# Where layer 0 branches on further expert passes: after its last planned pass, or at that pass's sixth step

**Profile.** One profiled execution on the slowest core, in us unless ns is written; L12 is line 12 of the kernel. 1 busy time (PEld: TensorE's weight loads), 2 busy tenths in 40 slices (PEclk: granted clock), 3 DMA queues, 4 the chain that ended last, 5 costly groups with the idle time before them and its releaser, 6 DMA issues.

```text
span 658.5 us, 19983 instructions
## 1 busy us (share of the span) xinstructions
PE 603.8 (92%) x7713; PEld 468.6 (71%) x7713; DVE 512.6 (78%) x1183; ACT 337.2 (51%) x628; POOL 113.8 (17%) x207
## 2 busy tenths in 40 slices
PE   6999999989779998989998699999988999999975
PEld 3646999975469988989986344444445898899973
DVE  6698999966789999999983585455566988969863
ACT  3542000013257887988873452223033988879871
POOL 2000000000152034323141100000003032325330
PEclk8999999998999998999999799999998999999998
DMA  8903000000669999999814930000023796969834
GB/s 292 340 1 130 3 2 3 2 4 1 223 256 334 325 326 308 325 336 328 302 20 112 379 137 0 1 0 1 1 96 143 238 345 191 367 171 378 246 106 144
DMA packets 34473, 113.90 MB, mean 173 GB/s; under 512 B 5032, under 2 KB 5624, under 8 KB 34240
## 3 DMA queue, kind: packets, MB, share of 16 engines
q1 hardware_dynamic: 29616, 107.20, 45.0%
q0 software_dynamic: 2400, 4.05, 4.2%
q10 hardware_dynamic: 2352, 1.23, 0.8%
HBM read 104.22 MB, written 8.24 MB: 171 GB/s over the span
## 4 chain that ended last, share of the span: by engine, by line
PE 64%; DVE 16%; issue 8%; ACT 6%; DMA 3%; POOL 1%; POOLq 0%; SPq 0%; ACTq 0%; DVEq 0%
PE pb L1857 11%; PE pb L1858 11%; PE pb L1859 11%; PE pb L1987 9%; DVE r_split L1180 8%; PE pb L2125 4%; ACT r_split L873 3%; PE pb L1877 3%; PE pb L1980 2%; PE pb L1981 2%; PE pb L2158 2%; PE pb L2160 2%; PE pb L2159 2%; DMA x_dram<-r_work,rows_i 1%; DVE r_work L1666 1%
## 5 line engine op out<-in xcount | busy, mean ns | idle before, releaser
L1857 PE MATMUL pb<-r_work,r_split 128*128 128x144 f16 (+9 forms) x800 | 143.7, 223 | 14.1 <-DVE r_work L1679 4.7
L1180 DVE SCALAR_TENSOR_TENSOR r_split<-r_stage,r_split 128x1024 f16<-128x1024 f32 (+1 forms) x104 | 142.5, 1384 | 15.9 <-ACT r_split L873 15.2
L1859 PE MATMUL pb<-r_work,r_split 128*128 128x144 f16 (+9 forms) x800 | 143.8, 224 | 0.0
L1858 PE MATMUL pb<-r_work,r_split 128*128 128x144 f16 (+9 forms) x800 | 143.8, 224 | 0.0
L873 ACT ACTIVATE r_split<-r_stage 128x1024 f16<-128x1024 f32 (+1 forms) x104 | 121.8, 1188 | 13.9 <-PE pb L2160 12.2
L2158 PE MATMUL pb<-r_work,r_split 128*128 128x64 f16 (+9 forms) x544 | 98.8, 223 | 5.1 <-DVE r_work L1666 2.4
L2159 PE MATMUL pb<-r_work,r_split 128*128 128x64 f16 (+9 forms) x544 | 98.8, 223 | 0.0
L2160 PE MATMUL pb<-r_work,r_split 128*128 128x64 f16 (+9 forms) x544 | 98.8, 223 | 0.0
L1857 PEld LDWEIGHTS pb<-r_work,r_split 128*128 128x128 f16 x800 | 78.1, 99 | 19.3 <-issue 8.7
L1987 PE MATMUL pb<-r_work 128*128 128x256 f16 x512 | 84.5, 274 | 1.0 <-issue 1.0
L1980 PE MATMUL pb<-r_work 128*128 128x64 f16 x512 | 83.9, 193 | 0.1
(11 more groups left out here) (303 smaller groups left out, 1244.7 us busy)
## 6 DMA issues: line engine op xcount, KB each, us to landing
r_stage<-in_chunks SPq DMA_DIRECT2D x72, 512.0 KB, 5.6
r_stage<-in_chunks SPq DMA_DIRECT2D x32, 768.0 KB, 5.8
r_gnn<-in_chunks SPq DMA_DIRECT2D x32, 768.0 KB, 7.1
r_gnn<-in_cheb_lin SPq DMA_DIRECT2D x3, 1024.0 KB, 9.0
x_dram<-x_sb SPq DMA_DIRECT2D x12, 256.0 KB, 6.4
r_split<-in_cheb_lin SPq DMA_DIRECT2D x3, 1024.0 KB, 16.2
x_sb<-x_dram SPq DMA_DIRECT2D x8, 256.0 KB, 4.2
x_sb<-in_x SPq DMA_DIRECT2D x4, 256.0 KB, 3.6
```

The costliest lines, as they stand in the source:

```text
L1180: V.scalar_tensor_tensor(x.lo(g), x.stage(g), W_SCALE, x.hi(g), ALU.mult, ALU.subtract)\
L1857: MM(o, sh, mh, start=start, stop=False)
L1858: MM(o, sh, ml, start=False, stop=False)
L1859: return MM(o, sl, mh, start=False, stop=stop)
```

**Starting point.**

| what | us |
|---|---|
| three timed executions | 659.85, 661.36, 661.51 |
| median | 661.36 |
| span of the profiled execution (no other time is given for it) | 658.5 |
| TensorE matmuls busy | 603.8 (92%) |
| VectorE busy | 512.6 (78%) |
| ScalarE busy | 337.2 (51%) |
| "issue" in the chain that ended last | 8% |

**Reference program.**

```python
x = x + _L0_gnn_ref(_layernorm(x), ...)
x = x + _L0_ffn_ref(_layernorm(x)[None], ...)[0]      # layer 0: top 2 of 8 experts
x = x + _L1_gnn_ref(_layernorm(x), ...)               # the Chebyshev stage
x = x + _L1_ffn_ref(_layernorm(x)[None], ...)[0]      # layer 1

# inside _L0_ffn_ref, for each expert:
gu = x @ Wgu + bgu
gate, up = jnp.split(gu, 2, axis=-1)
out = ((up + 1.0) * quick_gelu(gate)) @ Wd + bd
acc = acc + out * w_e[:, None]
```

**Patch.** In layer 0 the last planned pass now runs its first five steps ahead of the branch and its last three in each arm, on TensorE, VectorE and ScalarE. For layer 0 the condition is turned round: the arm with the further passes comes first in the code, and the planned arm second, with the Chebyshev stage right behind it. Layer 1 keeps its branch and its order. GpSimd and SyncE are not changed. The same instructions are executed for `n` = 0, apart from the branches.

```diff
@@ -375,6 +375,7 @@
         out_done = sem("out_done")
 
         ex = []
+        FORK = 5
 
         class Expert:
 
@@ -386,6 +387,7 @@
                 self.plan = PLAN[f]
                 self.base = len(self.plan)
                 self.chunks = self.base * J
+                self.branch_at = FORK if f == 0 else J
                 self.most = max([S] + [n for _, _, n in self.plan])
                 self.raws, self.ring = (8, 8) if f == 0 else (6, 12)
                 g = f"f{f}_"
@@ -1049,10 +1051,11 @@
             def experts(f):
                 x = ex[f]
                 gathered_hi(x, 0, 0)
+                end = x.base - 1
                 for e in range(x.base):
                     if x.final(e):
                         n = count_more(f, act)
-                    for j in range(J):
+                    for j in range(x.branch_at if x.final(e) else J):
                         expert_step(x, e, j, e % 2, e == 0)
 
                 def body(e, par):
@@ -1068,15 +1071,31 @@
                         nc.scalar.activation(back_hi[0:m, s, :], pb[4 + s][0:m, :], ACT.Identity,
                                              scale=back_share[0:m, s:s + 1]).then_inc(back_hi_ready, 1)
 
-                with act.If(n < 1):
-                    finish(x.base - 1)
-                with act.Else():
+                def planned_end():
+                    for j in range(x.branch_at, J):
+                        expert_step(x, end, j, end % 2)
+                    finish(end)
+
+                def more_end():
+                    for j in range(x.branch_at, J):
+                        expert_step(x, end, j, end % 2)
                     act.wait_ge(more_ready[f], 1)
                     for c in range(AHEAD):
                         weight_hi_more(x, x.base, c)
                     gathered_hi(x, x.base, x.base % 2)
                     further(act, x, n, body)
                     finish(n + (x.base - 1))
+
+                if f == 0:
+                    with act.If(n > 0):
+                        more_end()
+                    with act.Else():
+                        planned_end()
+                else:
+                    with act.If(n < 1):
+                        planned_end()
+                    with act.Else():
+                        more_end()
                 return n + (x.base - 1)
 
             def cheb_part_hi(n):
...
@@ -2236,13 +2273,29 @@
                                               stop=s == 1, skip_group_check=True)
                                 last.then_inc(back_psum, 1)
 
-                with pe.If(n < 1):
-                    finish(x.base - 1)
-                with pe.Else():
+                def planned_end():
+                    for j in range(x.branch_at, J):
+                        step(x, end, j, end % 2)
+                    finish(end)
+
+                def more_end():
+                    for j in range(x.branch_at, J):
+                        step(x, end, j, end % 2)
                     banks_read()
                     gather(x, x.base)
                     further(pe, x, n, body)
                     finish(n + (x.base - 1))
+
+                if f == 0:
+                    with pe.If(n > 0):
+                        more_end()
+                    with pe.Else():
+                        planned_end()
+                else:
+                    with pe.If(n < 1):
+                        planned_end()
+                    with pe.Else():
+                        more_end()
 
             keep_busy(1, 12)
             transpose_x(1)
```

More of the change, by code:

```diff
@@ L1729, in finish @@
                                                back_hi[0:m, s, :], ALU.mult, ALU.subtract).then_inc(back_lo_ready, 1)
-                with dve.If(n < 1):
-                    finish(x.base - 1)
-                with dve.Else():
+                def planned_end():
+                    for j in range(x.branch_at, J):
+                        expert_step(x, end, j, end % 2)
+                    finish(end)
+                def more_end():
+                    for j in range(x.branch_at, J):
+                        expert_step(x, end, j, end % 2)
                     list_codes(f)
@@ L1748, in experts @@
                     finish(n + (x.base - 1))
+                if f == 0:
+                    with dve.If(n > 0):
+                        more_end()
+                    with dve.Else():
+                        planned_end()
+                else:
+                    with dve.If(n < 1):
+                        planned_end()
+                    with dve.Else():
+                        more_end()
             def add_back(f, t):
```

**Effect.** Run time stayed within half a per cent, down by 0.33%.

The changed kernel takes 657.84 us (median of 20 executions, 655.85 to 661.68), the kernel before 659.92 us (20 executions, 656.88 to 663.63). The ratio is 0.9967, with a 95% interval of 0.9952 to 0.9981: faster by about 2.1 us.

The account below looks back on a forecast made before the run. Behind layer 0 VectorE was taken to set the transposes' start, and at the sixth step TensorE had no slack. From 661.4 us, minus 4.0 for the removed jump, plus 2.2 for the added one: 659.6 us, range 657.2 to 662.0.

Parts of the forecast that it names:

- the two jumps: Layer 0: the far jump removed at its end, worth about 4.0 us, and one added at the sixth step, costing 2.2.
- Removing the jump behind layer 0: Planned arm runs straight into the Chebyshev stage: parallel stalls of VectorE (4.00 us) and TensorE (3.81) go, about 4.0 once.
- The new jump at the sixth step: Last pass of layer 0: TensorE's stall delays everything behind it, 2.2 us, 1 to 4 possible; VectorE's stall is hidden.
- The clock and the filler don't add to it: Behind layer 0: they add nothing to the sum, since VectorE's normed x sets when TensorE's transposes start.
- The strongest way to a slower kernel: Late fetching keeps half of the 4.0 us stop, and TensorE's new stall is 3.8 us: 663.2 us in all.

**Why the forecast time was met, and its reasons were not.**

The main cause of the measured gain (657.84 us against 659.92, ratio 0.9967) is that the code behind the branch lies elsewhere. The change copies three steps into the arm that never runs, and so shifts all later code. The kernel before with such dead steps added, and the same instructions executed, took 657.77 us, ratio 0.9938 (0.9910 to 0.9967). With the arms in the new order but the branch still behind the eighth step, so that no steps are copied, the kernel took 661.68 us, ratio 1.0015 (0.9988 to 1.0043): no gain.

The forecast was 659.6 us, 1.8 us faster, within 657.2 to 662.0. That the time came near it was luck: the two jumps, which made up its whole sum, cancel in the traces, and the gain came from code that the sum left out. Its base was off as well: it took 661.4 us, the median of three executions, and twenty executions beside the changed kernel gave 659.92.

- **Removing the jump behind layer 0 takes away about 4.0 us on VectorE.** That held in the trace before: from the first add to the normed x 13.61 us before and 9.52 after, 4.09 less. But the stop there isn't constant. Two further traces of the kernel before show stops of 1.30 and 4.42 us in place of the 4.00 us.
- **The new jump at the sixth step costs 2.2 us on TensorE.** This step failed by its size. From VectorE's last reduction into `slots` in layer 0 to the end of the last pass (`back_share`) the changed kernel's two traces took 30.45 and 30.53 us, against 26.18 before: 4.3 us. TensorE idled 2.77 us at the branch (2.55 in the second trace), and then ran 22 matmuls in 2.76 us at a granted clock of 0.50 (1.2 of 2.4 GHz), where the kernel before took a matmul of this shape every 0.069 us, so 1.52 us for 22; that is over 1.2 us more. The price was taken from a jump whose visible stop is 1.90 us, and the low clock behind an idle stretch was left out. Removed 4.1 and added 4.3 leave nothing.
- **The clock and the filler don't add to it, as VectorE sets when the transposes start.** That failed too. In two of three traces of the kernel before TensorE's filler was late: stopped twice, it put the transposes 2.0 us and 1.1 us behind the end of the normed x (377.09 against 375.09 us, 375.63 against 374.56). In the changed kernel the filler runs through. From the same reduction into `slots` to VectorE's first Chebyshev term the mean of three traces before is 66.69 us, of two after 65.66. How much of this 1.0 us comes from the removed jump and how much from the place of the code, the runs don't tell for the changed kernel.
- **Missing: what lies behind.** Layer 1 wasn't in the sum, since none of its instructions changed. From VectorE's last reduction into `slots`, in the eighth of layer 1's nine passes, to the end of the ninth it took 20.35 to 20.59 us before and takes 18.9 after. With dead steps in VectorE's code alone it took 18.71 us and the kernel gained 0.22% (ratio 0.9978, 0.9962 to 0.9993); with dead steps in TensorE's and ScalarE's code alone it stayed at 20.97 us, and the kernel gained 0.41% by the other way (0.9959, 0.9938 to 0.9979): from layer 0's last reduction into `slots` to the first Chebyshev term it took 64.39 us. So the place of VectorE's code sets layer 1's part, and that of TensorE's or ScalarE's code the rest; those two were not parted. Something is lost as well: from the first Chebyshev term to layer 1's first reduction into `slots` it is 110.33 to 110.35 us before, 110.81 after, and 110.81 with dead steps in VectorE's code alone, about 0.5 us more.
- **The strongest way to a slower kernel**, half of the old stop staying and a new one of 3.8 us, was nearly right in its second half (4.3 us with the clock), and the time fell all the same.

The trace from which the prediction was worked out has the filler's second stop as well, of 1.17 us on TensorE:

```profile
372.16 4.06 PE L1877 MATMUL pb<-iota_n,zeros 128*128 128x512 f16 x18 [1.17 <-issue]
```

There the transposes start 1.62 us behind the start of the normed x (376.06 against 374.44 us), right behind the filler and with no wait for VectorE. In the changed kernel they start 0.59 us behind it (375.96 against 375.37), with a wait for VectorE. So the filler, not VectorE, set the start in that trace too.

The mechanism in layer 1 is read from rows. GpSimd stores a pass's rows and ScalarE waits, in the eighth of nine passes, until they have landed; from the store's start to its landing it is 12.58 us in the kernel before and 11.00 in the changed one. In the kernel before VectorE has a stop of 0.24 us with no wait but issue, in straight code, and its half of the weighing (the scaling of those rows by their share) starts late. GpSimd's store then starts, at 615.29 us, 0.12 us after a VectorE operation with two inputs instead of 0.21 us ahead of it. VectorE before:

```profile
613.76 0.75 DVE L1640 TENSOR_SCALAR r_work<-pb,slots 120x512 f32<-120x512 f32 x1 [0.24 <-issue]
614.43 0.22 DVE L1666 SCALAR_TENSOR_TENSOR r_work<-r_work 128x64 f16<-128x64 f32 x1
615.17 1.23 DVE L1180 SCALAR_TENSOR_TENSOR r_split<-r_stage,r_split 128x1024 f16<-128x1024 f32 x1 [0.52 <-ACT r_split L873]
```

and in the changed kernel, where the store starts at 616.00:

```profile
614.48 0.75 DVE L1659 TENSOR_SCALAR r_work<-pb,slots 120x512 f32<-120x512 f32 x1
615.27 0.23 DVE L1685 SCALAR_TENSOR_TENSOR r_work<-r_work 128x64 f16<-128x64 f32 x1
616.21 1.23 DVE L1199 SCALAR_TENSOR_TENSOR r_split<-r_stage,r_split 128x1024 f16<-128x1024 f32 x1 [0.72 <-ACT r_split L875]
```

The pattern holds in all eleven traces: the five with the 0.24 us stop (three of the kernel before, the new order with the late branch, the dead steps on TensorE and ScalarE) have a store of 2.61 or 2.62 us, the six without it one of 1.63. That the store is slow because of the VectorE operation ahead of it is the reading of these rows; no run parted the two. The Trainium skill, "GPSIMD Engine Reference", Specifications, says that the two engines share their SBUF interfaces and that operations of VectorE with two SBUF inputs contend for them; the 2.62 us of the store that starts behind such an operation agree, while the store of 1.63 us overlaps one too, so that what differs in these rows is which of the two starts first.

That the place of code matters at all agrees with the Trainium skill, "Runtime: NRT & Kernel Launch", Instruction fetch mechanics: it says that instructions are fetched ahead in order, in blocks of 16 KiB, and that a taken branch out of what is loaded waits for a transfer. The profile's instruction queue moved 69 packets with 1.13 MB, 16.4 KB each. Where the block edges lie in each engine's code was not measured, so that the 0.24 us and the filler's second stop are such edges is likely and not shown.

Open is the rest of the sum. Behind layer 1's ninth pass the two traces of the changed kernel are 1.2 to 1.9 us longer (16.2 and 16.5 us to the end, against 14.6 to 15.0). The clock granted there was down in both of them, 0.54 between 648 and 654 us in the first and 0.50 between 646 and 652 us in the second, against 0.95 between 648 and 654 us in the first trace before. The traces with dead steps are at 14.7 to 15.3. From the eighth reduction into `slots` to the end the traces of the changed kernel are 0.5 us shorter by their means (332.1 against 332.6 us), less than the 2.1 us that the medians give; two traces and three are too few to say which of them is the usual case.

**What to carry to other kernels.**

Moving a branch also moves all the code behind it, and that can be worth as much as the jump itself. Before a small gain is put down to a change in control flow, add as much dead code in the same place and time that: if it gains as much, the edit was a shift. Price a far jump on a bounding engine by its idle time and by the lower clock that follows, and judge a stop by more than one trace.

**What the runs showed of the hardware that had not been expected.**

- A far jump's stop varies from run to run and from place to place: on TensorE 2.53 to 4.93 us for the same jump in three traces before, on VectorE 1.30 to 4.42. With few other transfers (3 GB/s in the stop) it still took 2.55 and 2.77 us at the sixth step.
- 2.77 us of idle time behind busy matmuls was followed by 2.76 us at half the clock, and the full clock came back while TensorE kept on working.
- 0.24 us of delay on VectorE goes with a store that lands 1.6 us later after its start (12.58 against 11.00 us); by the reading above, which no run parted from others, by way of the order in which VectorE and GpSimd started.
